# A two-layer transformer kernel: the end of the second attention taken block by block, the router's gates moved behind the first expert tiles, and the second layer's first norm in two parts

**Trace summary.** One profiled execution on the slowest core, in us unless ns is written; L12 is line 12 of the kernel. 1 busy time (PEld: TensorE's weight loads), 2 busy tenths in 40 slices (PEclk: granted clock), 3 DMA queues, 4 the chain that ended last, 5 costly groups with the idle time before them and its releaser, 6 DMA issues.

```text
span 1163.7 us, 21275 instructions
## 1 busy us (share of the span) xinstructions
PE 1042.5 (90%) x8448; PEld 565.4 (49%) x8448; DVE 825.2 (71%) x1185; ACT 800.0 (69%) x1537; POOL 154.1 (13%) x200
## 2 busy tenths in 40 slices
PE   4878899989989999999999999999999969649993
PEld 4644688853433333333333333333333438638883
DVE  3657633337879999999999999999994053514553
ACT  2564533347679999999999999999999943105661
POOL 1002000007410000000000000000000010632453
PEclk9798999999989999999999999999999986559997
DMA  7000000000000000000000000000000000133674
GB/s 278 1 1 0 1 1 1 0 1 1 1 1 2 31 1 30 30 30 9 23 30 30 30 1 30 30 30 2 2 3 2 2 0 2 48 99 102 190 198 146
DMA packets 24001, 41.23 MB, mean 35 GB/s; under 512 B 6460, under 2 KB 13759, under 8 KB 23520
## 3 DMA queue, kind: packets, MB, share of 16 engines
q1 hardware_dynamic: 21120, 32.86, 8.9%
q0 software_dynamic: 2496, 4.27, 1.1%
q10 hardware_dynamic: 288, 2.76, 0.6%
HBM read 25.39 MB, written 15.15 MB: 35 GB/s over the span
## 4 chain that ended last, share of the span: by engine, by line
DVE 43%; PE 19%; issue 3%; another core or an unknown queue 2%; ACT 2%; DMA 1%; SPq 1%; POOLq 0%; POOL 0%; DVEq 0%
DVE mx L1505 41%; PE ps L1066 4%; PE ps L1038 3%; PE ps L1241 3%; PE ps L920 1%; PE ps L922 1%; PE ps L921 1%; PE ps L1214 1%; PE ps L1016 1%; PE ps L1007 1%; DMA b<-moe_in 1%; PE ps L1159 1%; PE ps L1190 1%; DMA yin<-yk 1%
## 5 line engine op out<-in xcount | busy, mean ns | idle before, releaser
L1505 DVE TENSOR_REDUCE mx<-ps 128x2 f32<-128x1024 f32 x512 | 586.3, 1213 | 31.2 <-PE ps L1007 31.2
L692 ACT ACTIVATE probs<-ps 128x512 f32<-128x512 f32 x1024 | 541.3, 597 | 49.1 <-PE ps L1066 38.9
L1066 PE MATMUL ps<-Qb,Ks 32*128 32x512 f32 x1024 | 328.5, 498 | 0.4 <-ACT probs L692 0.3
L1038 PE MATMUL ps<-probs,V 128*16 128x256 f32 x4096 | 320.6, 386 | 7.2 <-ACT U L686 7.2
L1007 PE MATMUL ps<-Ks,Qb 32*128 32x512 f32 x1024 | 256.3, 499 | 2.0 <-ACT Qb L698 1.1
L1066 PEld LDWEIGHTS ps<-Qb,Ks 32*128 32x128 f32 x1024 | 151.3, 183 | 212.7 <-issue 126.9
L1038 PEld LDWEIGHTS ps<-probs,V 128*16 128x16 f32 x4096 | 67.2, 94 | 134.3 <-issue 76.3
L1007 PEld LDWEIGHTS ps<-Ks,Qb 32*128 32x128 f32 x1024 | 95.5, 183 | 35.3 <-DVE mx L1505 18.4
L449 POOL TENSOR_SCALAR mhi<-mn 128x16 fp32r<-128x16 f32 x16 | 4.1, 253 | 439.1 <-DVE mn L1513 409.1
L773 ACT ACTIVATE eh<-ps,b 128x256 f32<-128x256 f32 x92 | 35.9, 476 | 31.4 <-PE ps L922 31.4
L505 POOL DMA_INDIRECT yk<-ye,target x46 | 46.6, 1014 | 72.6 <-DVE ye L1697 63.8
(11 more groups left out here) (289 smaller groups left out, 1339.2 us busy)
## 6 DMA issues: line engine op xcount, KB each, us to landing
w<-moe_in SPq DMA_DIRECT2D x46, 256.0 KB
buf<-zeros SPq DMA_DIRECT2D x11, 792.0 KB, 3.4
gz<-buf SPq DMA_DIRECT2D x23, 132.0 KB
FW<-ffn_in SPq DMA_DIRECT2D x1, 2824.5 KB, 12.4
yin<-yk SPq DMA_DIRECT2D x4, 512.0 KB
SW<-spectral_in ACTq DMA_DIRECT2D x1, 1479.5 KB, 9.3
DW<-mods_in ACTq DMA_DIRECT2D x1, 1219.0 KB, 5.8
x<-x_in SPq DMA_DIRECT2D x4, 256.0 KB, 10.7
```

The costliest lines, as they stand in the source:

```text
L692: act.activation(probs[:, 4 * (s % 4) + g, :], score(n), ACT.Exp, scale=SCALE1) \
L1038: last = pe.matmul(ps[32 * g:32 * g + VW, 6, queries], V[:, kt, col:col + VW], probs[:, 4 * (s % 4) + g, queries], start=(kt == 0 and half ...
L1066: pe.matmul(score(n), Ks[rows, hg, kt * P:kt * P + P], Qb[rows, hg, :], start=True, stop=True).then_inc(sem.st_ready, 1)
L1505: dve.tensor_reduce(mx[:, k // 16 % 2, k % 16 // 4, k % 4, 2 * pair:2 * pair + 2], ps[:, at:at + 2, :], AX, ALU.max).then_inc(sem.bank_rea ...
```

**Starting point.**

| what | value |
|---|---|
| time, median of 3 | 1162.86 us (1161.86 to 1164.93) |
| profiled execution, its own time | 1165.5 us |
| its span in the trace | 1163.7 us |
| PE busy | 1042.5 us (90%) |
| DVE busy | 825.2 us (71%) |
| ACT busy | 800.0 us (69%) |
| POOL busy | 154.1 us (13%) |
| granted TensorE clock, 980 to 1000 us | 0.70 |
| granted TensorE clock, 1000 to 1040 us | 0.50 |
| granted TensorE clock, 1060 to 1130 us | 1.00 |

**Reference program.**

```python
h = _layernorm(x) * (1 + ca) + sa
x = x + ga * _L1_attn_ref(h, qkv_w, qkv_b, fc_w, fc_b)   # ends in: attn_out @ fc_w.T + fc_b + h
h = _layernorm(x) * (1 + cb) + sb
x = x + gb * _L1_ffn_ref(h, rw1, rb1, rw2, rb2, W1, b1, W2, b2)

def _L1_ffn_ref(inputs, rw1, rb1, rw2, rb2, W1, b1, W2, b2):
    xf = inputs.reshape(T, D)
    score = relu(xf @ rw1 + rb1) @ rw2 + rb2
    _, topi = top_k(score, 2)
    gate = softmax(where(mask(topi), score, -inf))
    for e in range(8):
        y = relu(xf @ W1[e] + b1[e]) @ W2[e] + b2[e]
        out = out + gate[:, e:e + 1] * y
    return out
```

**Modification.**

- First norm of the second layer: rows 0 to 11 are normalised before the last feed-forward block comes out, rows 12 to 15 behind it. The first five query and key blocks (`early`) are split on VectorE straight from PSUM, and no longer by ScalarE and GpSimd.
- End of the attention: output projection (now with the gain in its weights, `fcg`), residual and statistics of blocks 0 to 2 stand in the last 20 steps, in place of idle products (`ahead`); GpSimd forms the rest of the residual early (`x_biased`). Block 3 follows after the last step. The second norm, its transposes and the router then go block by block.
- Router: picks and slots alone stay ahead of the stores. The gates, which scaled the expert rows, are made in five parts between the expert tiles; the two loaded terms are scaled at the end, one by VectorE and one by ScalarE. The sums of the experts' second biases (`bias_sums`) stand behind the last tile, and the 30 idle products before the first tile are gone.
- Expert weights: five buffers, one transfer for both matrices, the first three issued before the stores are awaited; the first biases stay on the chip (`b1_table`). The row loads have five buffers.

```diff
+            def expert_weights(i):
+                e = sp.value_load(expert[0:1, i:i + 1], min_val=0, max_val=EXP - 1)
+                if i > 4:
+                    sp.wait_ge(sem.ey_ready, i - 4)
+                sp.dma_start(w[:, i % 5, :, :], experts[:, :, bass.ds(e * FF, FF)]).then_inc(w_in[i % 5], 16)
+
+            def rows_in(i):
+                r = sp.value_load(place[0:1, i:i + 1], min_val=0, max_val=8 * EXP)
+                if i > 4:
+                    sp.wait_ge(sem.scaled, i - 4)
+                sp.dma_start(gz[:, i % 5, :, :], pairs[bass.ds(r * P, P), :, :]).then_inc(read_in[i % 5], 16)
+
+            for i in range(3):
+                expert_weights(i)
             sp.wait_ge(sem.sent, 16 * 2 * NT)
             for i in range(TILES):
-                e = sp.value_load(expert[0:1, i:i + 1], min_val=0, max_val=EXP - 1)
-                r = sp.value_load(place[0:1, i:i + 1], min_val=0, max_val=8 * EXP)
-                if i > 3:
-                    sp.wait_ge(sem.scaled, 2 * (i - 3))
-                sp.dma_start(gz[:, i % 4, :, :], pairs[bass.ds(r * P, P), :, :]).then_inc(read_in[i % 4], 16)
-                if i > 2:
-                    sp.wait_ge(sem.w1_lo, i - 2)
-                    sp.wait_ge(sem.eh_copied, 4 * (i - 2))
-                sp.dma_start(w1[:, i % 3, :], moe_in[:, bass.ds(e * FF + w1_at, FF)]).then_inc(up_in[i % 3], 16)
-                sp.dma_start(b1[:, i % 3, :], moe_in[:, bass.ds(e * FB + b1_at, FB)]).then_inc(up_in[i % 3], 16)
-                if i > 2:
-                    sp.wait_ge(sem.ey_ready, i - 2)
-                sp.dma_start(w2[:, i % 3, :], moe_in[:, bass.ds(e * FF + w2_at, FF)]).then_inc(w2_in[i % 3], 16)
+                rows_in(i)
+                if i < 2:
+                    expert_weights(i + 3)
+                elif i > 4:
+                    expert_weights(i)
...
+            pool.tensor_tensor(fcg[:, :], aw["fc"], gb[:, 2, :], ALU.mult).then_inc(sem.gains_made, 1)
+            pool.wait_ge(sem.ln_z, rows_made(2, 15))
+            pool.wait_ge(sem.zT_ready, TB * 2)
+            for b in range(TB):
+                part_z, xt = z[:, 4 * b:4 * b + 4, :], x[:, 4 * b:4 * b + 4, :]
+                pool.tensor_tensor(part_z, part_z, wide(gb[:, 3, :], [P, 4, P], 1), ALU.mult).then_inc(sem.z_scaled, 1)
+                pool.tensor_tensor(xt, xt, wide(gb[:, 4, :], [P, 4, P], 1), ALU.add).then_inc(sem.z_scaled, 1)
+                pool.wait_ge(sem.z_scaled, 2 * b + 2)
+                pool.tensor_tensor(xt, xt, part_z, ALU.add).then_inc(sem.x_biased, 1)
...
+                pool.wait_ge(sem.hT_ready, TB * 2 + b + 1)
+                pool.wait_ge(sem.hT_first, TB + b + 1)
+                block = slice(512 * b, 512 * b + 512)
+                pool.tensor_tensor(hT1[1][:, block], hT[:, block], hT1[0][:, block].bitcast(F32), ALU.subtract) \
+                    .then_inc(sem.hT_second, 1)
...
+            def ffn_c(tb, then=None):
                 for ob in range(FB):
+                    if ob == 2 and then:
+                        then()
...
-            ffn_c(TB - 1)
+            ffn_c(TB - 1, lambda: ln_std(2))
...
+            def modulated(b):
+                act.wait_ge(sem.zT_ready, TB * 2 + b + 1)
+                block = slice(512 * b, 512 * b + 512)
+                act.activation(hT1[0][:, block], bank(z_bank[b]), ACT.Identity, bias=modv[:, 9:10], scale=cv[:, 3:4]) \
+                   .then_inc(sem.hT_first, 1)
+                act.activation(hT[:, block], bank(z_bank[b]), ACT.Identity, bias=modv[:, 9:10], scale=cv[:, 3:4]) \
+                   .then_inc(sem.hT_ready, 1)
+
+            def relu(tb, fb):
+                if tb > 1 and fb == 0:
+                    act.wait_ge(sem.sc_ready, tb - 1)
+                act.wait_ge(sem.rh_ready, 4 * tb + fb + 1)
+                act.activation(rh[:, tb % 2, fb, :], bank(rh_bank[fb]), ACT.Relu, bias=mw["rb1"][:, fb:fb + 1]) \
+                   .then_inc(sem.rh_copied, 1)
+
             ln_std(3)
-            ln_out(3)
-
-
-            def router(tb):
-                if tb > 1:
-                    act.wait_ge(sem.sc_ready, tb - 1)
+            modulated(0)
+            modulated(1)
+            relu(0, 0)
+            relu(0, 1)
+            ln_std(3, 12)
+            relu(0, 2)
+            relu(0, 3)
+            modulated(2)
...
+            def heads(b):
+
+                if 0 < b < 3:
+                    pe.wait_ge(sem.oT_copied, b)
+                elif b == 3:
+                    pe.wait_ge(sem.bank_read, reads[-1])
+                for i in range(4):
+                    last = pe.transpose(ps[:, first_turn, i * P:i * P + P], z[:, 4 * b + i, :], ident)
+                last.then_inc(sem.oT_ready, 1)
+
+            def fc(b):
+
+                pe.wait_ge(sem.oT_copied, b + 1)
+                pe.wait_ge(sem.gains_made, 1)
+                if b == 0:
+                    pe.wait_ge(sem.rows_read, 16)
+                elif b < 3:
+                    pe.wait_ge(sem.aux_ready, b)
+                for i in range(4):
+                    last = pe.matmul(ps[:, last_turn, i * P:i * P + P], OnT[:, b % 2, i * P:i * P + P], fcg[:, :],
+                                     start=True, stop=True)
+                last.then_inc(sem.fc_ready, 1)
+
+            def ahead(n):
+
+                if n in (0, 3, 6):
+                    heads(n // 3)
+                elif n in (8, 11, 15):
+                    fc((n - 8) // 3)
+                else:
+                    if n == 13:
+                        pe.wait_ge(sem.oT_copied, 3)
+                    keep_warm()
...
-                    keep_warm()
+                    ahead(2 * (s - 236))
...
+            heads(3)
+            turn_z(0)
+            fc(3)
+            turn_z(1)
+            router(0)
+            turn_z(2)
+            router_scores(0)
+            turn_z(3)
+            router(1)
+            places(0)
+            router_scores(1)
+            router(2)
+            places(1)
+            router_scores(2)
+            router(3)
+            places(2)
+            router_scores(3)
+            places(3)
+            for b in range(TB):
+                last = pe.matmul(ps[:, 0, 0:EXP], cw["ones"], part[:, b, :], start=(b == 0), stop=(b == TB - 1))
+            last.then_inc(sem.count_ready, 1)
+
...
-            for _ in range(30):
-                pe.matmul(bank(1), hT1[0][:, 0:P], hT1[0][:, 0:512], start=True, stop=True)
...
+            turn_gates(0)
+            turn_gates(1)
+            for tb in range(TB):
+                bias_sums(tb)
+                if tb + 2 < TB:
+                    turn_gates(tb + 2)
...
+            variance(2)
+            inverse(2)
+            normal(2, 0, 12)
...
-            ln(2)
+            variance(2, 12)
+            inverse(2, 12)
+            normal(2, 12, NT)
...
+            for n in range(early):
+                kq, hg, tb = stacks[n]
+                dve.wait_ge(sem.kq_ready, n + 1)
+                dve.wait_ge(sem.kq_hi, n + 1)
+                if kq:
+                    dve.scalar_tensor_tensor(out=Qb[:, hg, :], in0=bank(item_bank("stack", n)), scalar=aw["qb1"][:, hg:hg + 1],
+                                             in1=hi[:, n % 4, :].bitcast(F32), op0=ALU.add, op1=ALU.subtract).then_inc(sem.first_filled, 1)
+                dve.scalar_tensor_tensor(out=(Ks, Qs)[kq][:, hg, tb * 512:tb * 512 + 512], in0=bank(item_bank("stack", n)),
+                                         scalar=(kb_one, aw["qb1"])[kq][:, hg:hg + 1], in1=hi[:, n % 4, :].bitcast(F32),
+                                         op0=ALU.add, op1=ALU.subtract).then_inc(sem.kq_done, 1)
...
+            def turned(b):
+                dve.wait_ge(sem.oT_ready, b + 1)
+                if b > 1:
+                    dve.wait_ge(sem.fc_ready, b - 1)
+                dve.tensor_copy(OnT[:, b % 2, :], bank(first_turn)).then_inc(sem.oT_copied, 1)
+
+            def residual(b):
+                dve.wait_ge(sem.fc_ready, b + 1)
+                dve.wait_ge(sem.x_biased, b + 1)
+                xt = x[:, 4 * b:4 * b + 4, :]
+                dve.tensor_tensor(xt, tiles4(bank(last_turn)), xt, ALU.add).then_inc(sem.aux_ready, 1)
+                dve.wait_ge(sem.aux_ready, b + 1)
+                ln_stats(3, b)
+
...
+            turned(0)
+            turned(1)
+            residual(0)
+            turned(2)
+            residual(1)
+            normalise(15)
+            residual(2)
+            variance(3)
+            normalise(16)
+            inverse(3)
+            normal(3, 0, 4)
+            turned(3)
+            normal(3, 4, 8)
+            residual(3)
+            variance(3, 12)
+            normal(3, 8, 12)
+            inverse(3, 12)
+            normal(3, 12, 16)
+            for b in range(TB):
+                twin(b)
             for tb in range(TB):
                 pick(tb)
-                gates(tb)
                 slots(tb)
...
+            def gates(part_):
+                if part_ == 0:
```

(152 more changed lines are left out.)

380 lines of the change are left out of this document (172 added, 208 removed).

**Effect.** Faster: a run takes 3.3% less time than it did.

The kernel after takes 1126.14 us (median of 9 executions, 1123.95 to 1130.08); beside it the kernel before took 1165.19 us (10 executions). The ratio is 0.9669 with a 95% interval of 0.9649 to 0.9688: 39 us less. The profiled execution took 1128.06 us by its own time, with a span of 1126.2 us.

What follows compares the result with a forecast made beforehand. Four stretches decide: the norm before the second attention, attention's end to the router, stores and row load up to the tiles, and tiles with tail. 1163 - 9.5 - 43 - 1 + 4 = 1113.5, plus 1.5 for dispatch stalls: 1115 us, range 1101 to 1130.

Steps and rivals of the forecast that it cites:

- The router's start, 20 us sooner after the attention: Attention's end to the router's first product: three of four blocks' projections, residuals and statistics move into idle-product slots, -20 us.
- The attention itself unchanged: First score maximum to attention's last copy: set at 0 us difference, with projections moved into slots that TensorE fills with idle products.
- The row load 27 us sooner: 32 indirect stores on GpSimd start about 27 us earlier but keep 1.28 us each: -27 us at the row load.
- a wait of the last blocks for router products on a slow clock: Stores before the row load: the last blocks wait for router products on a slow clock; no separate size given.
- The tiles 16 us sooner after the row load: Row load to first tile: without gates, bias sums and 30 idle products, tiles start some 5 us after it, another -16.
- the way in which the forecast saw the kernel end slower: Expert tiles: without idle products TensorE runs at 1.2 GHz, 3.8 us more for each of 23, about 1201 us; slower 0.03.
- The second layer's first norm, 9.5 us sooner: Before the second attention: only four row tiles and two blocks remain behind the last statistics; first scores at about 256.5 us, -9.5.
- The tail behind the last tile 4 us longer: Behind the last tile: gates and bias sums return, VectorE doing all base sums before any output, +4 us.
- Tile work, 1 us less: Expert tiles: work stays at 90 us, with deeper weight buffers worth -1 us.

**Why the prediction was right in direction and 11 us too low.**

**The main cause.** The kernel takes 39 us less mainly because the path from the attention's last copy to the first expert tile is 35.7 us shorter in the trace (122.3 to 86.6 us). Two parts make it up, each on the path that sets the end. The row load (SyncE's first load of sorted rows for the expert tiles) comes 20.7 us sooner after the attention, since the router and its stores no longer wait for all 16 tiles' projection, residual and norm. And the first tile product follows the row load after 6.4 us instead of 21.4, since the gates' bias sums and 30 idle products no longer stand between them. The second part alone, made in the kernel before, took 13.6 us off (1153.85 against 1165.68 us, ratio 0.9883, 0.9846 to 0.9920); the idle products alone are 9 us of it (1156.74 us). The first part is read from the traces; no run undoes it as a whole.

**The forecast.** It said 1115 us with a range of 1101 to 1130; the time, 1126.14 us, lies in the range. Its terms came to 49.5 us less; the trace shows 37.5. Point by point:

- *The router's start, 20 us sooner after the attention: right in size* (28.99 to 7.22 us, so 21.8). The forecast put it down to three of four blocks' projections moving into the last attention steps, in place of idle products, and most of it doesn't come from there. With blocks 0 to 2 put back behind the attention the router still started after 15.54 us: what the change does behind the attention gives 13.4 us, and the slots the other 8.3.
- *The attention itself unchanged: wrong, +5.4 us.* The forecast took the slots of the idle products as free room. The idle products lie on 32 of the 128 rows, and the trace has them at the same time as score products on 32 rows (two in 0.72 us, begun with a score product); a projection on 128 rows takes 1.16 us in which, but for its ends, no other product runs, and the exponentials then waited 0.86 us instead of 0.38. With idle products back in the slots the attention took 665.77 us; with the slots filled it took 671.6 to 672.3 us in three traces. Of the 8.3 us that the slots bring the router, the trace pays 6.5.
- *The row load 27 us sooner: 20.7, the mis-sized step.* The first store did come 28.5 us sooner. The forecast then let the 32 stores keep their time; but from the first store to the row load it took 54.9 us instead of 47.1, since GpSimd ran out of slots (the rows' places in the buffer, which the router makes block by block) twice, for 5.36 and 4.86 us, where in the kernel before it did once, for 2.87 us. The forecast named a wait of the last blocks for router products on a slow clock and gave it no price. The slow clock was there (0.50 from 980 to 996 us). What the forecast did not have is that signals (semaphores) from TensorE reached VectorE and ScalarE up to 9 us late in the time of GpSimd's stores. From the router's first product to the last slots it took 57.75 us; with the stores held until all slots were made, 51.45 us, and no signal was late. But stores under the router don't always do this: in the one execution with only GpSimd's clearing of V moved, they ran under the router as here, no signal was more than 0.6 us late, the stretch took 53.62 us and the row load came 24.6 us sooner than in the kernel before, nearer to the 27. So, by these two traces, some 4 us of the lack go with the late signals; what brings them about stays open.
- *The tiles 16 us sooner after the row load: right* (15.0), and the way in which the forecast saw the kernel end slower, that TensorE would run the tiles at 1.2 GHz without the idle products, did not come. In the kernel after the granted clock is 1.00 from 1017 to 1070 us, with 8 idle products left ahead of the tiles; in the kernel before with no idle product at all it was 0.86 in the first 15 us of the tiles and 1.00 then, and the tiles took 1.8 us longer.
- *The second layer's first norm, 9.5 us sooner: 3.6, mis-sized.* The cut of the work is as forecast (1.12 us of normalising instead of 4.19). But the change also adds a clearing of the value tiles V on GpSimd (3.51 us; the kernel before only sets V's columns of ones, in 0.52 us at 324 us) and puts it right behind the last residual, where VectorE's addition of epsilon on 4 values a row took 2.24 us instead of 0.17 and ended with it. The rest of the norm hangs on that: TensorE was busy 3.44 of the 6.00 us from 244 to 250 us, and its granted clock was 0.50 from 250 to 256 us, the lower of its two levels of 1.2 and 2.4 GHz (0.60 in the mean to 258 us). With the clearing moved, in one execution, the addition took 0.17 us, the granted clock stayed at 1.00, and the stretch from the last feed-forward activation to the first score maximum took 15.08 us instead of 20.03, which is 8.6 less than before and close to the forecast. Of these 4.95 us, 2.1 are the addition's; the other 2.9 go with the clock, and one of three traces of the kernel before shows such a fall without any clearing, so they are not shown to be the clearing's. The forecast has no term for the clearing, which the cut diff above doesn't show and the whole one does. The Trainium skill ("SBUF — State Buffer", section "Who interferes with whom") says that GpSimd and a VectorE operation such as tensor_scalar in a two-port mode take a shared pair of ports in turn, each for a whole instruction; the trace agrees, with those 2.24 us.
- *The tail behind the last tile 4 us longer: 1.7.* Behind the tiles the bias sums run at a granted clock of 0.94, from 1107.56 to 1113.77 us, 6.2 us, where they took 20.8 before, begun under the stores (1023.5 to 1044.3 us). Tile work, 1 us less: right (1.2).

Against the forecast's terms: 5.9 at the norm, 5.4 in the attention, 6.3 at the row load and 1.0 at the tiles' start on one side, 2.3 in the tail, 0.2 in the tiles and 4.1 in the unchanged first layer on the other: 12.0 us, all of the gap between 49.5 and 37.5. The first layer's 4.1 us are luck: the change doesn't touch it, and without them the traces would stand 16 us apart from the forecast.

What stays open: whether the stores hold up TensorE's signals, by which way, and why they didn't in one of the six traces with stores under the router; what the filled slots are worth net (1.8 us in the traces, some 5 in the times); the block-wise order behind the attention by itself; and the two-part norm by itself, of which only the clearing of V was tried.

**What to carry to other kernels.**

Work that doesn't feed the next stage (here bias sums) belongs behind that stage, and idle products in front of it have to earn their time: take both off the path before any work is shortened. A slot that idle products fill is not free for real products; price it by the rows of the engine that they share with what runs beside them, and take first what a finer order behind the slot gives for nothing. Where a clearing is added off the critical path, ask what it overlaps there. Where a series of stores starts sooner, ask whether what it waits for comes as fast as it stores: 7 of the 28 us by which the first store came sooner were lost in waits for slots.

**What the runs showed of the hardware.**

- While GpSimd issued indirect stores (one each 1.27 us), VectorE and ScalarE went on 7.9 and 9.3 us after the TensorE product they waited for; with the stores held it was 0.04 and 0.10 us. Such waits stand in five of the six traces with stores under the router, and not in the sixth, where it was 0.05 and 0.10 us. The trace calls such a wait "remote" or "another core", on a program of one core.
- An indirect store's row is not its transfer: GpSimd's last store of the kernel after ends at 1006.80 us in the trace and the row load that waits for it starts at 1011.24. The Trainium skill ("Perfetto Trace Analysis", section "DMA Instruction — SWDGE (GPSIMD)") says that the profiler ends such a row when the descriptors are made and not when the data has moved; the 4.4 us here agree.
- A 3.5 us clearing on GpSimd stretched a 0.17 us VectorE operation to 2.24 us, in each of three traces. With the fall of the clock that followed, whose cause is not settled, the stretch was 4.95 us longer than in the one trace with the clearing elsewhere.
